# Graph attention with three-pass fp32r products: the preparation in another order, and the second x with a buffer of its own

### Which function is being tuned?

```python
# x: (128, 64, 384) float32, adj: (128, 64, 64) int32 of 0 and 1 in these inputs
dep_emb = dep_emb_table[adj]
hi = einsum('bid,de->bie', x, W1_w[:384])[:, :, None, :] + dep_emb @ W1_w[384:] + W1_b
hj = einsum('bjd,de->bje', x, W2_w[:384])[:, None, :, :] + dep_emb @ W2_w[384:] + W2_b
A = softmax(where(adj != 0, sum(hi * hj, axis=-1), -1e9), axis=2)
h = relu(einsum('bij,bjd->bid', A, x) @ gcn_w + gcn_b)
y = x + h @ Wo_w + Wo_b
out = (y - mean(y)) / sqrt(var(y) + 1e-5)        # over the last axis
```

### What was edited?

All loads are issued by SyncE, in another order: the embedding first, then w1, the dep rows of the weights with their biases, w2 in three pieces with a semaphore each, the first x, gcn_w, its bias, the second x into y[:, 1] (a buffer that the output uses later), the adjacency, wo, its bias, the residuals. The second x no longer waits for the buffer of the first, and VectorE turns it at the end of the preparation. TensorE computes the bias rows before it turns w2, turns w2 by pieces, and obtains w as a 385th column of the product for G, so that three reductions on VectorE go and the column's split comes with that of G. In the first group VectorE does the type check ahead of its last addition for xw, and not behind it. Not shown: the declarations of buffers and semaphores, general_path's scratch in another bank, and the residual's wait for one bias alone.

```diff
...
@@ -262,21 +263,24 @@
                     sp.dma_start(x_in[quadrant(q), :, :], x_blocks[g, q]).then_inc(x_loaded, 16)
 
 
+            sp.dma_start(emb_sb[:, :], emb).then_inc(emb_loaded, 16)
             for k in range(K):
                 sp.dma_start(w1_d[:, k, :], as_transposed(w1[0:D, :])[:, k, :]).then_inc(w1_loaded[k], 16)
-            sp.dma_start(w2_d[:, :, :], as_transposed(w2[0:D, :])).then_inc(w2_loaded, 16)
-            sp.dma_start(emb_sb[:, :], emb).then_inc(emb_loaded, 16)
             for w, b, dst in ((w1, b1, w1_dep), (w2, b2, w2_dep)):
                 sp.dma_start(dst[0:DEP, :], w[D:D + DEP, :]).then_inc(dep_loaded, 16)
                 sp.dma_start(dst[DEP:DEP + 1, :], b.rearrange("(a n) -> a n", a=1)).then_inc(dep_loaded, 16)
+            for k in range(K):
+                sp.dma_start(w2_d[:, k, :], as_transposed(w2[0:D, :])[:, k, :]).then_inc(w2_loaded[k], 16)
             load_x(0)
             sp.dma_start(gcn_raw[:, :, :], as_transposed(gcn_w)).then_inc(gcn_loaded, 16)
+            sp.dma_start(xw_bias[:, 0:D], row_on_all(gcn_b)).then_inc(gcn_b_loaded, 16)
+            for q in range(Q):
+                sp.dma_start(x_in1[quadrant(q), :, :], x_blocks[1, q]).then_inc(x1_loaded, 16)
             for n in range(AP):
                 tiles = slice(n * AT, (n + 1) * AT)
                 sp.dma_start(adj_sb[:, tiles, :], adj_tiles[:, tiles, :]).then_inc(adj_loaded[n], 16)
-            sp.wait_ge(xT_ready, K)
-            load_x(1)
             sp.dma_start(wo_raw[:, :, :], chunked(wo)).then_inc(wo_loaded, 16)
+            sp.dma_start(wo_bias[:, :], row_on_all(wo_b)).then_inc(wo_b_loaded, 16)
             for s in range(2):
                 sp.dma_start(x_res[:, s, :, :], x_groups[s]).then_inc(res_loaded[s], 16)
 
...
@@ -302,6 +306,10 @@
                 sp.wait_ge(xT_ready, K * g)
                 load_x(g)
 
+            def first_load():
+                sp.wait_ge(xT_ready, K)
+                load_x(2)
+
             def load_residual(i, o):
 
                 g = sp.snap(group(i, o))
...
@@ -344,14 +352,10 @@
             pool.memset(half[:, :], -0.5).then_inc(const_ready, 1)
             pool.memset(minus_half[:, :], -0.5).then_inc(const_ready, 1)
             pool.memset(minus_one[:, :], -1.0).then_inc(const_ready, 1)
-            pool.dma_start(wo_bias[:, :], row_on_all(wo_b)).then_inc(bias_loaded, 16)
-            pool.dma_start(xw_bias[:, 0:D], row_on_all(gcn_b)).then_inc(bias_loaded, 16)
-
-
             pool.iota(type_iota[:, :], pattern=[[1, NT]], base=0, channel_multiplier=0,
                       allow_small_or_imprecise_dtypes=True).then_inc(const_ready, 1)
 
-            pool.wait_ge(bias_loaded, 32)
+            pool.wait_ge(wo_b_loaded, 16)
             pool.wait_ge(const_ready, 6)
 
             def residual(i, o):
...
@@ -415,15 +419,16 @@
             for c in range(K):
                 act.wait_ge(turned_w, c + 1)
                 act.activation(w1_e[:, c, :], wide[c][:, 0:D], ACT.Copy).then_inc(w_e_act, 1)
-            act.wait_ge(turned_w, K + 2)
-            act.activation(w2_e[:, 1, :], turn[1][:, 0:D], ACT.Copy).then_inc(w_e_act, 1)
-
             act.wait_ge(turned_emb, 1)
             act.activation(embT[0:DEP, :], turn[K][0:DEP, P:P + NT], ACT.Copy).then_inc(embT_ready, 1)
+            act.wait_ge(dep_done, 1)
+            act.activation(w2_e[:, :, D], turn[K][:, D:D + K], ACT.Copy).then_inc(w_e_act, 1)
+            act.wait_ge(turned_w, K + 2)
+            act.activation(w2_e[:, 1, 0:D], turn[1][:, 0:D], ACT.Copy).then_inc(w_e_act, 1)
 
             def g_high(k):
                 act.wait_ge(g_done, k + 1)
-                act.activation(g_hi[:, k, :], wide[k][:, 0:D], ACT.Copy).then_inc(g_hi_ready, 1)
+                act.activation(g_hi[:, k, 0:D + 1], wide[k][:, 0:D + 1], ACT.Copy).then_inc(g_hi_ready, 1)
 
             def edge_test(n):
 
...
@@ -523,19 +528,18 @@
                 exp_scores(i, o)
                 h_high(i, o)
 
+            g_high(0)
             x_high(0, 0)
-            for k in range(K):
+            for k in range(1, K):
                 g_high(k)
             act.wait_ge(gcn_loaded, 16)
             act.activation(gw_hi[:, :, 0:D], gcn_raw[:, :, :], ACT.Copy).then_inc(gw_hi_ready, 1)
+            act.wait_ge(zeroed, 3)
+            act.wait_ge(g_hi_ready, K)
+            act.activation(gw_hi[:, :, D], g_hi[:, :, D], ACT.Copy).then_inc(gw_hi_ready, 1)
             act.wait_ge(const_ready, 3)
-            edge_test(0)
-            edge_test(1)
-            act.wait_ge(zeroed, 3)
-            act.wait_ge(uwc_ready, 2 * K)
-            act.activation(gw_hi[:, :, D], w_col[:, :], ACT.Copy).then_inc(gw_hi_ready, 1)
-            edge_test(2)
-            edge_test(3)
+            for n in range(AP):
+                edge_test(n)
             steps(act, step)
             result(0, GROUPS - 2)
             for t in range(T - 1):
...
@@ -556,12 +560,8 @@
 
             def w_low():
                 dve.wait_ge(zeroed, 3)
-                dve.wait_ge(uwc_ready, 2 * K + 1)
-                dve.wait_ge(gw_hi_ready, 2)
-                dve.tensor_tensor(gw_lo[:, :, D], w_col[:, :], gw_hi[:, :, D],
-                                  ALU.subtract).then_inc(gw_ready, 1)
-                dve.wait_ge(gw_ready, 2)
-                dve.wait_ge(bias_loaded, 32)
+                dve.wait_ge(g_lo_ready, K)
+                dve.tensor_copy(gw_lo[:, :, D], g_lo[:, :, D]).then_inc(gw_ready, 1)
 
             def edge_bias(pieces):
 
...
@@ -644,12 +644,17 @@
             def turn_x(i, o):
 
                 g, s = group(i, o), o % 2
-                dve.wait_ge(x_loaded, 16 * Q * (g + 1))
-                if o >= 2:
+                blocks = x_in1 if o == 1 else x_in[:, :, :]
+                if o == 0:
+                    dve.wait_ge(x_loaded, 16 * Q)
+                elif o == 1:
+                    dve.wait_ge(x1_loaded, 16 * Q)
+                else:
+                    dve.wait_ge(x_loaded, 16 * Q * g)
                     dve.wait_ge(score_done, g - 1)
                 for k in range(K):
                     dve.transpose(xT[:, s, k, :].rearrange("p (m b) -> p m b", b=B),
-                                  x_in[:, :, :].rearrange("p m (a k) -> p k m a", k=K)[:, k, :, :]
+                                  blocks.rearrange("p m (a k) -> p k m a", k=K)[:, k, :, :]
                                   ).then_inc(xT_ready, 1)
 
             def x_low(i, o, k):
...
@@ -799,17 +804,16 @@
                 if more and o > 0:
                     turn_x(i, o + 1)
                 for t in range(T):
+                    if o == 0 and t == T - 1:
+                        edge_flag()
+                        dve.wait_ge(bias_ready, AP)
+                        general_path()
                     dve.wait_ge(xw_done, T * g + t + 1)
                     dve.tensor_tensor(xw[:, t, 0:D + 1], turn[t][:, 0:D + 1], xw_bias[:, :],
                                       ALU.add).then_inc(xw_ready, 1)
                     if o == 0:
-                        if t == T - 2:
-                            edge_flag()
                         edge_bias(bias_pieces[t])
                 if o == 0:
-                    dve.wait_ge(bias_ready, AP)
-                    general_path()
-                    turn_x(i, 1)
                     x_low(i, 1, 0)
                 score_offsets(i, o)
                 if o == 0:
...
@@ -863,28 +867,28 @@
             dve.memset(gw_lo[:, :, D:XC].bitcast(F32), 0.0).then_inc(zeroed, 1)
             for c in (0, K - 1):
                 dve.wait_ge(turned_w, K + c + 1)
-                dve.tensor_copy(w2_e[:, c, :], turn[c][:, 0:D]).then_inc(w_e_dve, 1)
+                dve.tensor_copy(w2_e[:, c, 0:D], turn[c][:, 0:D]).then_inc(w_e_dve, 1)
             turn_x(0, 0)
+            g_low(0)
             for k in range(K):
                 x_low(0, 0, k)
-
+            g_low(1)
+            g_low(2)
+            gw_low()
+            w_low()
             b1_all, b2_all = ps_score[:, 0:D], turn[K][:, 0:D]
-            sums = [(w2_d[:, k, :], b1_all, u_col[:, k:k + 1]) for k in range(K)]
-            sums += [(w1_d[:, k, :], b2_all, w_col[:, k:k + 1]) for k in range(K)]
-            for n, (rows, b_all, total) in enumerate(sums):
-                if n < K:
-                    g_low(n)
-                if n == 0:
-                    dve.wait_ge(dep_done, 1)
-                if n == K:
-                    gw_low()
-                dve.tensor_tensor_reduce(y[:, n // T, n % T, :], rows, b_all, 1.0, 0.0, ALU.mult, ALU.add,
-                                         total).then_inc(uwc_ready, 1)
-            dve.tensor_copy(y[:, 1, T - 2, :], b2_all).then_inc(b2_copied, 1)
+            dve.wait_ge(dep_done, 1)
+            for k in range(K):
+                dve.tensor_tensor_reduce(y[:, 0, k, :], w2_d[:, k, :], b1_all, 1.0, 0.0, ALU.mult, ALU.add,
+                                         u_col[:, k:k + 1]).then_inc(uwc_ready, 1)
```

(69 more changed lines are left out.)

### What did one profiled run look like?

How to read it: one execution, slowest core, us unless ns; L and a number is a source line. 1 busy time by engine, 2 the same in 40 slices (tenths; PEclk the granted TensorE clock), 3 DMA queues, 4 the chain that set the end, 5 groups by cost and what they waited for, 6 DMA issues and landing times.

```text
span 399.1 us, 10147 instructions
## 1 busy us (share of the span) xinstructions
PE 381.3 (96%) x3957; PEld 345.0 (86%) x3957; DVE 295.5 (74%) x677; ACT 142.3 (36%) x259; POOL 82.6 (21%) x83
## 2 busy tenths in 40 slices
PE   6898699999999999999999999999999999999993
PEld 6577489898989989898989989898989989898992
DVE  0386959869595968869595968869595977868495
ACT  2263142433424342433424342433424342433324
POOL 2003300311304040311304040311304040311304
PEclk9999699999999999999999999999999999999998
DMA  7997404262607153262607154262607153222204
GB/s 177 213 207 230 79 2 81 83 158 81 159 9 183 44 134 103 79 158 79 158 10 170 57 134 103 79 158 79 158 10 170 57 133 104 80 80 82 79 3 158
DMA packets 60530, 43.07 MB, mean 108 GB/s; under 512 B 42878, under 2 KB 60160, under 8 KB 60512
## 3 DMA queue, kind: packets, MB, share of 16 engines
q1 hardware_dynamic: 60384, 42.42, 43.5%
q0 software_dynamic: 128, 0.39, 0.5%
HBM read 30.23 MB, written 12.58 MB: 107 GB/s over the span
## 4 chain that ended last, share of the span: by engine, by line
PE 90%; DVE 5%; DMA 3%; POOL 1%; issue 1%; SPq 0%; ACT 0%; DVEq 0%; POOLq 0%
PE turn L990 49%; PE wide L990 26%; PE ps_score L1052 6%; PE wide L1096 5%; DMA w_d<-in_L_gnn_W_w 3%; PE wide L935 2%; DVE stats L733 1%; DVE y L724 1%; DVE xT_lo L657 1%; DVE xT L651 1%; PE turn L915 1%; PE ps_score L1096 0%; SPq L266 0%; DVE probT L671 0%; DVE h_lo L782 0%
## 5 line engine op out<-in xcount | busy, mean ns | idle before, releaser
L803 DVE TENSOR_TENSOR xw<-turn,xw_bias 128x385 f32<-128x385 f32 x64 | 35.5, 558 | 59.3 <-PE turn L990 59.3
L371 POOL TENSOR_TENSOR rstd<-var_eps,minus_half 128x4 f32<-128x4 f32 x15 | 15.3, 1020 | 274.3 <-DVE var_eps L744 274.3
L990 PE MATMUL turn<-wo_hi,h_hi 128*128 128x384 f32 x192 | 67.6, 352 | 0.1
L990 PE MATMUL turn<-gw_lo,xT_hi 128*128 128x386 f32 x192 | 65.4, 341 | 0.0
L990 PE MATMUL turn<-gw_hi,xT_lo 128*128 128x386 f32 x192 | 65.4, 341 | 0.0
L990 PE MATMUL turn<-gw_hi,xT_hi 128*128 128x386 f32 x192 | 65.0, 338 | 0.0
L990 PE MATMUL turn<-wo_hi,h_lo 128*128 128x384 f32 x192 | 64.3, 335 | 0.0
L990 PE MATMUL turn<-wo_lo,h_hi 128*128 128x384 f32 x192 | 64.2, 334 | 0.0
L990 PE MATMUL wide<-xT_hi,g_hi 128*128 128x512 f32 x144 | 58.4, 405 | 5.3 <-DVE xT_lo L657 5.3
L361 POOL TENSOR_TENSOR x_res<-x_res,wo_bias 128x1536 f32<-128x1536 f32 x16 | 56.2, 3512 | 33.9 <-DMA x_res<-in_x 33.5
L478 ACT ACTIVATE yT<-wide,u_col 128x512 f32<-128x512 f32 x48 | 32.8, 687 | 80.3 <-PE wide L990 80.2
(11 more groups left out here) (97 smaller groups left out, 561.8 us busy)
## 6 DMA issues: line engine op xcount, KB each, us to landing
x_in<-in_x SPq DMA_DIRECT2D x64, 192.0 KB, 4.1
x_res<-in_x SPq DMA_DIRECT2D x16, 768.0 KB, 4.6
out<-y SPq DMA_DIRECT2D x14, 768.0 KB, 5.6
adj_sb<-in_adj SPq DMA_DIRECT2D x4, 512.0 KB, 7.9
out<-y SPq DMA_DIRECT2D x8, 192.0 KB, 1.9
w_d<-in_L_gnn_W_w SPq DMA_DIRECT2D x3, 192.0 KB, 2.5
w_d<-in_L_gnn_W_w SPq DMA_DIRECT2D x1, 576.0 KB, 10.1
gcn_raw<-in_L_gnn_gcn_w SPq DMA_DIRECT2D x1, 576.0 KB, 10.2
```

The lines of the kernel that those rows point to most:

```text
L371: pool.tensor_tensor(rstd[:, s, :], var_eps[:, :], minus_half[:, :], ALU.pow).then_inc(ln_step, 1)
L803: dve.tensor_tensor(xw[:, t, 0:D + 1], turn[t][:, 0:D + 1], xw_bias[:, :], ALU.add).then_inc(xw_ready, 1)
L990: mm = pe.matmul(dst, lhs, rhs, start=(k == 0 and n == 0), stop=(k == K - 1 and n == 2))
```

### How long did it take before?

| | before |
|---|---|
| time, median of 3 (lowest to highest) | 400.47 us (398.55 to 401.19) |
| profiled execution: its time, its span | 401.05 us, 399.1 us |
| TensorE busy | 381.3 us, 96% |
| VectorE busy | 295.5 us, 74% |
| ScalarE busy | 142.3 us, 36% |
| GpSimd busy | 82.6 us, 21% |
| mean granted TensorE clock | 0.988 of full |
| loads of GpSimd's own queue (the two bias rows for all partitions) | 0.39 MB |
| chain that ended last, by engine | PE 90%, DVE 5%, DMA 3%, POOL 1%, issue 1% |

### What happened to the run time?

The kernel now needs 0.63% less time.

| | before | after |
|---|---|---|
| time, median of 20 (lowest to highest) | 400.07 us (397.75 to 402.72) | 397.71 us (394.95 to 400.97) |
| ratio to before, 95% interval | | 0.9937 (0.9916 to 0.9958) |
| profiled execution: its time, its span | 401.05 us, 399.1 us | 397.69 us, 395.4 us |
| TensorE busy | 381.3 us | 380.1 us |
| mean granted TensorE clock | 0.988 | 0.983 |

A forecast was written before the change was run, and what follows sets the result against it. TensorE, busy for 96% of the span, was taken as the bound. About 2.7 us from the preparation and about 2 us from the gap gave 400.5 - 4.7 = 395.8 us, 391.0 to 399.8 us in 8 of 10 cases.

The forecast's parts named there:

- only the first 50 us can give time: Whole kernel: from the third group on nothing touches TensorE, so time can only come from the first 50 us, where it waits.
- GpSimd as the limit of the gap: First group: GpSimd's residual additions, 36.40 to 43.23 us, stretched VectorE's subtraction to 3.10 us and do not move.
- the preparation's 2 to 3 us: Before the product of x with the folded weight: w2 in pieces and reordered loads start it 2 to 3 us earlier.
- the gap's 2 us: TensorE's 5.33 us idle until 43.83 us and the half clock after it: turning the second x early saves about 2 us.
- what could be brought forward behind GpSimd: VectorE's subtractions, offsets and softmax before the transposed probabilities, done at 49.75 us, come only 2 to 4 us earlier.
- The wait that could have made it slower: Type check: last adjacency piece lands late, TensorE waits some 3 us, subtraction falls behind GpSimd; 401.5 us.
- the size of the preparation: Work before the first large product: that product starts 2 to 3 us earlier, counted as about 2.7 us.

### Why was the prediction right in direction and twice too large?

- **The outcome and its main cause.** 397.71 us were measured against 400.07 us, a gain of 2.4 us (ratio 0.9937); 395.8 us were forecast, a gain of 4.7 us, with a range of 391.0 to 399.8 us. The gain comes from the preparation and the early second x together, and a good part of what they offer is lost to GpSimd: its two additions of the output bias to the residuals start when the residuals land (36.40 us before, 36.46 us after) and shut out VectorE's operations with two operands in SBUF. With the additions held back until VectorE has no such work, the changed kernel took 391.13 us and the kernel before 396.56 us. So the change is worth 5.4 us by the medians where GpSimd stays out of the way (four and five runs, whose intervals leave 2.1 to 8.1 us), and 2.4 us as it stands.

- **Right in the main, but not wholly: that only the first 50 us can give time.** In the profiled executions the row sums of the first group come 2.76 us earlier. Another 0.6 us is won behind it: from there to the row sums of the last group it takes 324.46 to 324.48 us in three traces with the preparation as it was, and 323.87 to 323.88 us in three with the changed one. The prediction had nothing there; why it is so is open.

- **Right: GpSimd as the limit of the gap.** That a subtraction of 3.10 us where 0.65 was its work had ended just after GpSimd's additions was read as a collision. In the trace after, two subtractions took 3.94 us each, while the first, before GpSimd started, took 0.68. With the additions moved they took 1.29 us together. The Trainium skill, "SBUF — State Buffer", section "SBUF: two separate sides", describes the port pair that VectorE shares with GpSimd as an exclusive lock for a whole instruction, which also a VectorE operation with two SBUF inputs needs against a GpSimd operation that reads SBUF. The traces agree: in the kernel before, the addition for xw, with one operand in PSUM, took 0.56 us beside GpSimd's addition (line below), and the transposes some 0.85 us each, as elsewhere.

```profile
36.74 0.56 DVE L803 TENSOR_TENSOR xw<-turn,xw_bias 128x385 f32<-128x385 f32 x1 [0.46 <-PE turn L990]
```

- **Wrong: that the preparation's 2 to 3 us pass through and the gap's 2 us are added to them.** This is the step that failed. The landing of the residuals starts GpSimd's additions at a time that no part of the change moves, so time won ahead of it is kept only as far as VectorE's work with two SBUF operands gets done before 36.4 us. The preparation and the moved type check without the early second x took 399.06 us (ratio 0.9978, 0.9956 to 1.0000): in its trace the first product started 2.3 us earlier, and yet the row sums of the first group came at 57.50 us, against 57.34 us before. With the early second x alone the kernel before took 399.87 us (0.9988, 0.9962 to 1.0014), with the row sums at 57.02 us. Together they won 2.4 us, with the row sums at 54.58 us, as only then the first subtraction and the two offset operations were done when GpSimd started at 36.46 us (they ended at 35.79 and 36.58 us); two subtractions were left, and each waited out one addition.

- **Mis-sized: what could be brought forward behind GpSimd.** The forecast was that the transposed probabilities come 2 to 4 us earlier; they came 1.5 us earlier (49.75 us before, 48.29 us after). They did not set the end either: the second y product ended behind them, 2.8 us earlier than before. It still met 4.2 us of waits in place of 5.3 and ran at half clock from about 41 to 47 us. Of the clock, the trace shows that it fell behind a wait of 3.00 us; with the waits gone the same stretch had 1.00 throughout, and the 27 matmuls took 6.54 us where the kernel before needed 8.57 us.

- **The wait that could have made it slower came, in small.** As the strongest way to a slower kernel the prediction named that the last adjacency piece lands behind the second x and TensorE waits some 3 us for the type check. The piece did land late: TensorE waited 0.8 us for the type check's sums, where it had not waited before.

- **Only roughly settled: the size of the preparation.** It was forecast that the first large product starts 2 to 3 us earlier; in the two profiled executions the first product's first matmul started 3.5 us earlier (23.23 to 19.76 us), and the last product for xw ended 2.6 us earlier (36.72 to 34.09 us). But this start moves by 1 to 2 us between executions: in two more traces with the preparation as it was it stood at 21.22 and 21.86 us, in two more with the changed one at 21.39 and 20.89 us. Three traces on each side give a mean difference of 1.4 us (22.10 - 20.68), so the 2.7 us that the sum had for the preparation may be too large in itself; how much of the miss is this and how much is GpSimd's floor stays open. With the preparation as it was, the transposes of w2 waited for its landing, at 12.24 us in the trace with the latest start and at 10.89 us in that with the earliest. With the changed one they waited for no load: they came later where the clock fell before the bias products (last section). What each piece of the preparation (w2 by parts, the bias products ahead, the sums by TensorE) or the moved check brings by itself was not tried and stays open.

### What carries over to other kernels?

Look for the work that starts on its own clock, here two GpSimd additions that begin when a load lands: time won ahead of it is not kept unless the work that it blocks is finished first. So two changes can be worth more together than one by one: here the row sums of the first group came 0.16 us later with the one, 0.32 us earlier with the other, and 2.76 us earlier with both. Where an operation of VectorE with two SBUF operands takes several times its usual duration and ends just behind a GpSimd operation, try moving the GpSimd operation beside transposes or operations that read PSUM before shortening anything else: two waits on a semaphore that existed already were worth 6.6 us in the changed kernel (391.13 against 397.71 us), nearly three times the whole change.

### What did the runs show of the hardware that was not expected?

- The two engines took turns where both queued. GpSimd's second addition had its operands and followed directly on the first, and yet one VectorE operation came in between, in each of three traces where both queued, and never two (with the changed kernel GpSimd's second addition is recorded from 39.86 us on, and VectorE's subtraction, 0.68 us of work, ended at 40.45 us); GpSimd's second addition then took 3.91 us where 3.52 us is its length undisturbed. So in these traces each VectorE operation with two SBUF operands that met the additions lost up to one whole addition; more than two additions in a row stand in no run here.
- The clock also fell in the preparation, with either order of it, and with the old order in two traces of three only. In the changed kernel TensorE was busy for 4.12 of the 5 us from 5 to 10 us, and the granted clock still stood at 0.50 from 11 to 13 us, during the transposes of w2. In the profiled execution of the kernel before it was busy for only 2.83 of the same 5 us, and the clock stayed at 1.00; but with GpSimd's additions held back, in that kernel, TensorE was busy for 2.71 of these 5 us and the clock stood at 0.50 from 8 to 14 us:

```profile
8.00:10.00 2.00, 2.00 (x11) 1.83 (x9) 0.00 (x0) 1.25 (x3) 0.00 (x0) 0.50 1.15 219
10.00:12.00 2.00, 1.19 (x6) 1.06 (x6) 0.12 (x1) 0.00 (x0) 0.00 (x0) 0.50 1.30 184
```

  In all, five of six traces have such a fall. What it hangs on is not settled by these runs. It cost the nine transposes nothing that can be measured (2.18 us at 1.00 and at 0.50 with the preparation as it was). It did cost the bias products that the change put ahead of them: two of them took 0.81 us at full clock in the changed kernel, 1.34 us at the lowered clock where the second x was late, and 1.49 us where GpSimd's additions were held back, and the first large product started at 19.76, 20.89 and 21.39 us in the same order.

```profile
8.53 0.81 PE L924 MATMUL turn<-w_dep,embT 65*128 65x384 f32 x2
```

```profile
8.26 1.34 PE L920 MATMUL turn<-w_dep,embT 65*128 65x384 f32 x2
```

```profile
8.61 1.49 PE L926 MATMUL turn<-w_dep,embT 65*128 65x384 f32 x2
```
